# Two attention layers and a mixture of experts: expert weights moved ahead in the transfer queue, new instruction orders, value products issued four at a time

### Which function is being tuned?

```python
q = _ln(latents, sa_ln_g, sa_ln_b)
x = latents + _mha(q, q, sa_in_w, sa_in_b, sa_out_w, sa_out_b)
qc = _ln(x, ca_q_ln_g, ca_q_ln_b)
kv = _ln(tokens, ca_kv_ln_g, ca_kv_ln_b)
x = x + _mha(qc, kv, ca_in_w, ca_in_b, ca_out_w, ca_out_b)
# _mha: softmax(q k^T / sqrt(8)) v per head, then the output projection
# mixture of experts:
h = _ln(x, ln_g, ln_b)
vals, idx = top_k(h @ rw.T + rb, 2)
gates = softmax(vals)
h1 = gelu(einsum('nd,efd->enf', h, fc1_w) + fc1_b[:, None, :], approximate=False)
eo = einsum('enf,edf->end', h1, fc2_w) + fc2_b[:, None, :]
return x + (eo[idx, arange(N)[:, None], :] * gates[..., None]).sum(1)
```

### Which lines change?

- `load_w2` of all eight experts and the first two `load_w1` stand at the head of the second part of SyncE's list; before, they stood behind the transfers of the first context keys. The other `load_w1` move ahead of the cross queries' transfers.
- All `cut_w1` on GpSimd move ahead: the first two directly behind `first_parts("sc", 1)`, the last ahead of unit 4's rows; before, they stood between the rows of units 3 and 7.
- The second batch's context (its statistics, normalization, transpose, keys and values) is worked at the start, beside the first's; `split("kc", 1)` stands among the maxima of unit 2 in place of unit 6, so it is no longer directly ahead of `split("cc", 1)` in the order in which `low` is used.
- `times_v`, four products a call, is issued mostly alone; before, always in twos. In TensorE's list the 48 calls stand in 24 runs without another step between them before, and in 40 after.
- The orders of all five lists and of the two `misc` banks follow from this; no function is altered, and the arithmetic is the same.

The diff, cut to the lists of transfers and GpSimd and to parts of VectorE's and TensorE's (ScalarE's list changes in the same way):

```diff
@@ -47,11 +47,10 @@
 
 
 
-BANKS = """xT.0 sq.0.0 sq.0.1 xT.1 sk.0.0 sc.1 sk.0.1 vs.0 vs.1 cT.0 cv.0 kc.0 m.0 m.1 m.2 oT.0.0.0 oT.0.0.1 m.3 aT.0.0
-op.0.0 yT.0 cq.0.0 cq.0.1 cT.1 oT.0.1.0 cv.1 oT.0.1.1 kc.1 aT.0.1 op.0.1 m.4 yT.1 cc.1 m.5 m.6 m.7 m.8 m.9
-oT.1.0.0 oT.1.0.1 aT.1.0 op.1.0 m.10 wT.0 m.11 rt.0 gT.0 bb.0 oT.1.1.0 oT.1.1.1 aT.1.1 op.1.1 wT.1 rt.1 gT.1
-bb.1"""
-SPLITS = """sq.0.1 sc.1 sk.0.1 kc.0 cq.0.1 kc.1 cc.1"""
+BANKS = """xT.0 sk.0.1 sq.0.0 sq.0.1 xT.1 sk.0.0 vs.1 sc.1 cT.0 vs.0 cv.0 kc.0 cT.1 m.0 cv.1 kc.1 m.1 m.2 oT.0.0.1 oT.0.0.0
+aT.0.0 op.0.0 m.3 yT.0 cq.0.0 cq.0.1 m.4 oT.0.1.0 oT.0.1.1 aT.0.1 op.0.1 m.5 yT.1 cc.1 m.6 m.7 m.8 m.9 m.10
+oT.1.0.0 oT.1.0.1 aT.1.0 op.1.0 m.11 wT.0 rt.0 gT.0 bb.0 oT.1.1.0 oT.1.1.1 aT.1.1 op.1.1 wT.1 rt.1 gT.1 bb.1"""
+SPLITS = """sk.0.1 sq.0.1 sc.1 kc.0 kc.1 cq.0.1 cc.1"""
@@ -63,7 +62,7 @@
 
 
 
-SPREAD = (("cc", 1), ("kc", 0), ("kc", 1), ("sc", 1))
+SPREAD = (("kc", 0), ("kc", 1), ("sc", 1), ("cc", 1))
@@ -319,15 +318,15 @@
             def load_w2(e):
                 sp.dma_start(w2_sb[:, e], w2[:, e]).then_inc(ld_w2, 16)
 
-            set_q(0, 0, 1, 0); set_q(0, 0, 1, 1); set_q(0, 0, 1, 2); set_q(0, 0, 1, 3); store("sc", 1, 0); store("sc", 1, 1)
-            store("sc", 1, 2); store("sc", 1, 3); store("sc", 1, 4); store("sc", 1, 5); spread("sc", 1, 0)
-            spread("sc", 1, 1); spread("sc", 1, 2); spread("sc", 1, 3); spread("sc", 1, 4); store("kc", 0, 0)
-            store("kc", 0, 1); store("kc", 0, 2); spread("kc", 0, 0); load_w2(0); load_w1(0); load_w1(1); load_w2(1)
-            load_w2(2); load_w2(3); load_w2(4); load_w2(5); load_w2(6); load_w2(7); set_q(1, 0, 1, 0); load_w1(2)
-            set_q(1, 0, 1, 1); set_q(1, 0, 1, 2); load_w1(3); set_q(1, 0, 1, 3); store("kc", 1, 0); store("kc", 1, 1)
-            load_w1(4); store("kc", 1, 2); load_w1(5); store("cc", 1, 0); store("cc", 1, 1); spread("kc", 1, 0)
-            store("cc", 1, 2); spread("cc", 1, 0); spread("cc", 1, 1); spread("cc", 1, 2); load_w1(6); spread("cc", 1, 3)
-            load_w1(7)
+            load_w2(0); load_w2(1); load_w2(2); load_w2(3); load_w2(4); load_w2(5); load_w2(6); load_w2(7); load_w1(0)
+            load_w1(1); set_q(0, 0, 1, 0); set_q(0, 0, 1, 1); set_q(0, 0, 1, 2); set_q(0, 0, 1, 3); store("sc", 1, 0)
+            store("sc", 1, 1); store("sc", 1, 2); store("sc", 1, 3); store("sc", 1, 4); store("sc", 1, 5)
+            spread("sc", 1, 0); store("kc", 0, 0); store("kc", 0, 1); load_w1(2); spread("sc", 1, 1); spread("sc", 1, 2)
+            spread("sc", 1, 3); store("kc", 1, 0); store("kc", 1, 1); spread("sc", 1, 4); store("kc", 0, 2)
+            spread("kc", 0, 0); load_w1(3); store("kc", 1, 2); spread("kc", 1, 0); load_w1(4); load_w1(5); load_w1(6)
+            load_w1(7); set_q(1, 0, 1, 0); set_q(1, 0, 1, 1); set_q(1, 0, 1, 2); set_q(1, 0, 1, 3); store("cc", 1, 0)
+            store("cc", 1, 1); store("cc", 1, 2); spread("cc", 1, 0); spread("cc", 1, 1); spread("cc", 1, 2)
+            spread("cc", 1, 3)
             out_t = out.rearrange("(t p) d -> p t d", p=128)
@@ -420,18 +419,18 @@
             power("x", 1)
             nc.gpsimd.memset(v_self[:, :, :, :, DH:DH + 1], 1.0).then_inc(v_ones["vs"], 1)
             nc.gpsimd.memset(v_cross[:, :, :, :, DH:DH + 1], 1.0).then_inc(v_ones["cv"], 1)
-            add_self_bias(); first_parts("sq", 0, 1); power("c", 0); norm_context(0, 0); norm_context(0, 1)
-            first_parts("sc", 1); first_parts("sk", 0, 1); first_parts("kc", 0); set_max_rows(0, 0); set_max_rows(0, 1)
+            add_self_bias(); first_parts("sk", 0, 1); power("c", 0); norm_context(0, 1); first_parts("sq", 0, 1)
+            norm_context(0, 0); power("c", 1); norm_context(1, 1); norm_context(1, 0); first_parts("sc", 1); cut_w1(0)
+            cut_w1(1); first_parts("kc", 0); set_max_rows(0, 0); set_max_rows(0, 1); first_parts("kc", 1)
             set_max_rows(0, 2); set_max_rows(0, 3); set_max_rows(1, 0); set_max_rows(1, 1); set_max_rows(1, 2)
-            set_max_rows(1, 3); power("c", 1); set_max_rows(2, 0); set_max_rows(2, 1); zero_max_rows(0, 0)
-            norm_context(1, 0); set_max_rows(2, 2); set_max_rows(2, 3); set_max_rows(3, 0); zero_max_rows(0, 1)
-            power("y", 0); set_max_rows(3, 1); set_max_rows(3, 2); set_max_rows(3, 3); add_cross_bias(0); norm_context(1, 1)
-            first_parts("cq", 0, 1); zero_max_rows(1, 0); zero_max_rows(1, 1); cut_w1(0); cut_w1(1); first_parts("kc", 1)
-            set_max_rows(4, 0); set_max_rows(4, 1); power("y", 1); add_cross_bias(1); cut_w1(2); cut_w1(3)
-            first_parts("cc", 1); set_max_rows(5, 0); set_max_rows(5, 1); cut_w1(4); cut_w1(5); set_max_rows(6, 0)
-            set_max_rows(6, 1); cut_w1(6); cut_w1(7); set_max_rows(7, 0); set_max_rows(7, 1); set_max_rows(8, 0)
-            set_max_rows(8, 1); set_max_rows(9, 0); set_max_rows(9, 1); set_max_rows(10, 0); power("w", 0)
-            set_max_rows(10, 1); set_max_rows(11, 0); set_max_rows(11, 1); power("w", 1)
+            set_max_rows(1, 3); cut_w1(2); zero_max_rows(0, 0); cut_w1(3); zero_max_rows(0, 1); set_max_rows(2, 0)
+            set_max_rows(2, 1); set_max_rows(2, 2); power("y", 0); set_max_rows(2, 3); set_max_rows(3, 0); cut_w1(4)
+            set_max_rows(3, 1); set_max_rows(3, 2); first_parts("cq", 0, 1); set_max_rows(3, 3); add_cross_bias(0)
+            cut_w1(5); cut_w1(6); zero_max_rows(1, 0); cut_w1(7); set_max_rows(4, 0); set_max_rows(4, 1)
+            zero_max_rows(1, 1); power("y", 1); set_max_rows(5, 0); add_cross_bias(1); set_max_rows(5, 1)
+            first_parts("cc", 1); set_max_rows(6, 0); set_max_rows(6, 1); set_max_rows(7, 0); set_max_rows(7, 1)
+            set_max_rows(8, 0); set_max_rows(8, 1); set_max_rows(9, 0); set_max_rows(9, 1); set_max_rows(10, 0)
+            set_max_rows(10, 1); power("w", 0); set_max_rows(11, 0); set_max_rows(11, 1); power("w", 1)
@@ vector engine @@
...
-            norm_latents(0); norm_latents(1); split_direct("sq", 0, 0, 0); split_direct("sq", 0, 0, 1); split("sq", 0, 1)
-            context_stats(0); split_direct("sk", 0, 0, 0); split_direct("sk", 0, 0, 1); maxima(0); maxima(1); maxima(2)
-            maxima(3); maxima(4); maxima(5); split("sc", 1); split("sk", 0, 1); maxima(6); maxima(7); negmax_split(0)
-            maxima(8); maxima(9); maxima(10); maxima(11); maxima(12); maxima(13); maxima(14); maxima(15); maxima(16)
-            negmax_split(1); maxima(17); maxima(18); maxima(19); maxima(20); split("kc", 0); maxima(21); maxima(22)
-            maxima(23); negmax_split(2); context_stats(1); maxima(24); maxima(25); maxima(26); maxima(27); maxima(28)
...
-            maxima(39); maxima(40); negmax_split(4); maxima(41); take("op", 0, 1); maxima(42); maxima(43); maxima(44)
-            maxima(45); norm_rows(0, 1); maxima(46); maxima(47); maxima(48); negmax_split(5); split("kc", 1); maxima(49)
-            maxima(50); maxima(51); maxima(52); maxima(53); split("cc", 1); maxima(54); maxima(55); negmax_split(6)
-            maxima(56); maxima(57); maxima(58); maxima(59); maxima(60); maxima(61); maxima(62); maxima(63); maxima(64)
...
+            norm_latents(0); norm_latents(1); context_stats(0); split_direct("sq", 0, 0, 0); split_direct("sq", 0, 0, 1)
+            context_stats(1); split("sk", 0, 1); split("sq", 0, 1); split_direct("sk", 0, 0, 0); split_direct("sk", 0, 0, 1)
+            maxima(0); maxima(1); maxima(2); maxima(3); maxima(4); split("sc", 1); maxima(5); maxima(6); maxima(7)
+            negmax_split(0); maxima(8); maxima(9); maxima(10); maxima(11); maxima(12); maxima(13); split("kc", 0)
+            maxima(14); maxima(15); negmax_split(1); maxima(16); maxima(17); maxima(18); maxima(19); maxima(20)
+            split("kc", 1); maxima(21); maxima(22); maxima(23); negmax_split(2); maxima(24); maxima(25); maxima(26)
+            maxima(27); take("oT", 0, 0, 1); take("oT", 0, 0, 0); maxima(28); maxima(29); maxima(30); maxima(31)
...
+            maxima(49); maxima(50); maxima(51); norm_rows(0, 1); maxima(52); maxima(53); maxima(54); maxima(55)
+            negmax_split(6); maxima(56); maxima(57); split("cc", 1); maxima(58); maxima(59); maxima(60); maxima(61)
+            maxima(62); maxima(63); negmax_split(7); maxima(64); maxima(65); maxima(66); maxima(67); maxima(68); maxima(69)
...
@@ tensor engine @@
-            fill("xT", 0); fill("sq", 0, 0); fill("sq", 0, 1); fill("xT", 1); fill("sk", 0, 0); fill("sc", 1); pass1(0)
-            pass1(1); pass1(2); fill("sk", 0, 1); pass1(3); fill("vs", 0); pass1(4); pass1(5); fill("vs", 1); fill("cT", 0)
-            pass1(6); pass1(7); pass1(8); fill("cv", 0); fill("kc", 0); pass1(9); pass1(10); fill("m", 0); pass1(11)
-            pass1(12); pass1(13); pass1(14); pass2(0); pass1(15); pass2(1); pass2(2); pass1(16); pass1(17); pass2(3)
-            pass1(18); pass2(4); pass1(19); fill("m", 1); pass2(5); pass1(20); pass2(6); pass1(21); times_v(0); times_v(1)
```

(120 more changed lines are left out.)

22 lines of the change are left out of this document (3 added, 19 removed).

### What did one profiled run look like?

The page is one execution under the profiler, slowest core; times in us unless marked ns, Lnnn a source line. Parts: engine busy times, 40 slices in busy tenths (PEclk is TensorE's granted clock), DMA queues, the critical chain, the costliest instruction groups (busy, mean ns, idle before and its releaser), DMA issues.

```text
span 205.0 us, 3664 instructions
## 1 busy us (share of the span) xinstructions
PE 176.5 (86%) x1252; PEld 126.9 (62%) x1252; DVE 116.9 (57%) x292; ACT 114.5 (56%) x230; POOL 74.6 (36%) x123
## 2 busy tenths in 40 slices
PE   6648986599989897966858999999999999999994
PEld 5325964456535463433324566553699999899993
DVE  2488597388844999938637879871022345222122
ACT  4951344178678433743326857798666529574630
POOL 2334608067988887954309412421000010000000
PEclk9999999799999999995799999999999999999999
DMA  5931123422990023336150000000000000100000
GB/s 166 293 119 49 28 90 116 129 91 63 367 333 8 0 83 96 118 95 250 43 156 24 0 5 0 0 3 0 3 0 0 3 0 2 30 0 3 0 0 26
DMA packets 9874, 14.30 MB, mean 70 GB/s; under 512 B 1232, under 2 KB 5976, under 8 KB 9592
## 3 DMA queue, kind: packets, MB, share of 16 engines
q1 hardware_dynamic: 9152, 13.71, 20.3%
q10 hardware_dynamic: 704, 0.36, 0.8%
HBM read 10.66 MB, written 3.67 MB: 70 GB/s over the span
## 4 chain that ended last, share of the span: by engine, by line
PE 52%; DVE 16%; DMA 13%; ACT 7%; issue 5%; POOL 3%; SPq 1%; ACTq 1%; DVEq 0%; POOLq 0%
PE s L784 31%; PE avp L784 13%; DVE negmax L598 6%; PE misc L784 5%; DMA q_place_cc<-low 4%; DMA k_rows<-low 3%; DVE q_op L656 3%; DMA k_rows_self<-low 3%; DVE own_part L639 2%; DMA k_self<-k_rows_self 2%; DMA w_sb<-w_dram 2%; ACT probs L508 2%; ACT q_op L490 2%; DVE low L618 1%; PE misc L831 1%
## 5 line engine op out<-in xcount | busy, mean ns | idle before, releaser
L598 DVE TENSOR_REDUCE negmax<-s 128x1 f32<-128x512 f32 (+1 forms) x96 | 61.1, 684 | 18.7 <-PE s L784 18.6
L498 ACT ACTIVATE probs<-s 128x512 f32<-128x512 f32 x96 | 53.5, 594 | 30.9 <-PE s L784 30.0
L386 POOL TENSOR_SCALAR q_op<-negmaxT,col 8x256 fp32r<-8x256 f32 x64 | 30.1, 481 | 28.6 <-ACT negmaxT L486 28.6
L784 PE MATMUL s<-k_cross,q_op 128*128 128x512 f32 x64 | 26.9, 458 | 8.3 <-DVE negmax L598 4.3
L508 ACT ACTIVATE probs<-s,col 128x256 f32<-128x256 f32 x64 | 24.8, 484 | 13.5 <-PE s L784 10.9
L784 PE MATMUL s<-q_op,k_cross 128*128 128x512 f32 x64 | 27.0, 453 | 1.9 <-POOL q_op L386 1.4
L784 PEld LDWEIGHTS s<-k_cross,q_op 128*128 128x128 f32 x64 | 12.2, 197 | 16.8 <-issue 10.6
L343 POOL TENSOR_TENSOR rstd<-veps,mhalf 128x2 f32<-128x2 f32 (+1 forms) x8 | 6.3, 791 | 37.2 <-DVE veps L577 37.0
L784 PE MATMUL s<-k_self,q_op 128*128 128x256 f32 x64 | 14.9, 345 | 5.7 <-issue 3.9
L784 PEld LDWEIGHTS s<-q_op,k_cross 128*128 128x128 f32 x64 | 11.8, 194 | 11.7 <-ACT probs L498 6.0
L784 PE MATMUL s<-wT_hi,w_hi 128*128 128x256 f32 x64 | 18.9, 295 | 0.0
(11 more groups left out here) (102 smaller groups left out, 254.6 us busy)
## 6 DMA issues: line engine op xcount, KB each, us to landing
w_sb<-w_dram SPq DMA_DIRECT2D x16, 256.0 KB, 6.1
k_cross<-k_rows SPq DMA_DIRECT2D x2, 1024.0 KB, 5.8
k_rows<-part SPq DMA_DIRECT2D x4, 256.0 KB
pw<-proj_dram SPq DMA_DIRECT2D x3, 256.0 KB, 5.6
c_sb<-ctx_in_dram SPq DMA_DIRECT2D x2, 256.0 KB, 7.5
k_self<-k_rows_self SPq DMA_DIRECT2D x1, 512.0 KB, 3.3
k_rows<-low SPq DMA_DIRECT2D x2, 256.0 KB
q_op<-q_rows SPq DMA_DIRECT2D x8, 48.0 KB
```

What stands on the lines that cost most here:

```text
L386: nc.gpsimd.tensor_scalar(q_op[0:MAX_ROWS, b, groups[gi], j, :], negmaxT[:, u % 2, L * gi:L * (gi + 1)].bitcast(F32), col[0:MAX_ROWS, MAX_ ...
L498: nc.scalar.activation(probs[:, n % NP_TILES, :], s2[:, n % S2_BANKS, :], ACT.Exp, scale=SCALE).then_inc(probs_ready, 1)
L598: nc.vector.tensor_reduce(dst, scores, AXX, ALU.max, negate=True).then_inc(s1_read, 1)
L784: return nc.tensor.matmul(dst, lhsT, rhs, start=start, stop=stop)
```

### How long did it take before?

| what | value |
|---|---|
| time, median of 3 runs | 208.04 us (207.4 to 208.13) |
| profiled execution, its own time | 206.79 us |
| span of that execution in the profile | 205.0 us |
| TensorE matmul busy | 176.5 us (86%) |
| VectorE busy | 116.9 us (57%) |
| ScalarE busy | 114.5 us (56%) |
| GpSimd busy | 74.6 us (36%) |
| GpSimd on one piece of `cut_w1` in the chain of waits (L393, L395) | 0.63 us and 1.28 us |
| moved by DMA over the span | 14.30 MB, mean 70 GB/s |

### Did it help?

Slower: a run takes 2.9% more time than it did.

The changed kernel takes 214.12 us (median of 4 runs, 212.83 to 216.11) against 207.72 us for the kernel before, a ratio of 1.0289 (95% interval 1.0232 to 1.0346): 2.9% slower, where 201.5 us was forecast. Some executions of a kernel fall into a slower state; ratios leave these out and medians do not, so a ratio differs a little from the quotient of the medians. The profiled execution took 216.11 us, 2.0 us above the median, with a span of 214.3 us. So the profile is read here for where time is lost, and the amounts of gain and loss are taken from the timed runs.

What follows compares the result with a forecast made beforehand. TensorE, nearly full in the later stretches, sets the end; only its earlier waits and lower clock can be saved. 6 + 2.5 - 2.1 = 6.4 us saved of 208.04; forecast 201.5 us, between 196.5 and 207.0, chance of faster 0.77.

Steps and rivals of the forecast that it cites:

- 6 of 9.2 us saved at the switch to the second batch's cross attention: Around that switch TensorE idles 7.1 us and loses 2.1 us to a lower clock; 6 us of these 9.2 counted as saved.
- some fifty: Number of maxima by which the change was said to bring the rest of the context keys forward.
- 2.5 us saved at the self projections: TensorE's 4.3 us idle between 30 and 40 us should shrink by about 2.5 us, more second products standing before its reader.
- GpSimd's eight cuts eat the gain: Eight cuts, 15 us, ahead of unit 4's rows on busy GpSimd hold the second products: 209.5 us; chance of slower overall 0.15.
- Sixteen more switches to value products cost 2.1 us: On TensorE, each switch from score to value products costs 0.13 us; 16 more of them cost 2.1 us.

### Why was the prediction wrong?

**The main cause.** The change brought the second batch's context keys and the expert weights forward into the stretch from 38 to 70 us, where they opened three waits that lie side by side: TensorE waited for the self queries of the second batch, VectorE for the one buffer through which the rests go (what is left of keys and queries after the cut to float32r), GpSimd for a weight load. All three hang on one in-order queue of transfers. Any one of them was enough to keep most of the time: with one taken away the kernel took 214.1 to 214.8 us, with two 210.5 to 215.5 us. Only with all three gone did the time fall, to 202.94 us, 11 us below the changed kernel (214.12 us) and 2.2% below the kernel before.

**The step that failed.** The prediction priced the moved work at its new place with GpSimd's cuts alone; what the early stores, loads and splits do to the steps next to them it put at nothing. So it counted 2.5 us saved at the stall of the second batch's self projections, from the products put ahead of their reader, and overlooked the transfers put ahead of the read. TensorE's gap there grew from 3.94 to 8.12 us, and behind it stood the two other waits.

**The three waits, each with its number.**
- The queue: two key stores and a weight load were issued between the read of the self keys and the first read of the self queries. That read was issued at 40.63 us in place of 34.21, and TensorE went on at 50.30 us in place of 38.37: 9.7 us after the issue, where the kernel before took 4.2 us. With the reads put ahead of the stores TensorE went on at 42.54 us, 4.3 us after the issue (38.24 us) and with no gap directly before.
- The shared buffer: VectorE's split of the second batch's context keys waits until the rest of the first batch's is stored, in both kernels; in the changed one only 7 row maxima lie between the two splits in VectorE's list, in place of 28. The first batch's rest landed at 58.7 us, before the change at 49.6 us. While TensorE itself was late this wait showed as 0.5 us; with the reads ahead it was 11.5 us. With the reads ahead and the weights late, a buffer of its own for the second batch's rest removed the wait and took 11.0 us off the whole time.
- GpSimd: the fourth weight load stood in the queue behind that same landing, and the cut of it stood in GpSimd's list ahead of the maxima rows that the second batch's self attention needs. With the two other waits gone GpSimd waited 10.54 us for the load and TensorE 14.82 us for GpSimd.

About the first wait, the Trainium skill ("DMA: Bandwidth & Descriptors", section "Queues, rings and completion order") says that each DMA engine consumes the descriptors of one queue in ring order. The traces agree: 9.7 us behind other transfers, 4.2 and 4.3 us without them.

**Point by point.**
- "6 of 9.2 us saved at the switch to the second batch's cross attention": the mechanism was right, the size too large. VectorE's wait of 4.0 us there, for the key rest to leave the buffer, did go. But the trip of the cross queries still left TensorE a gap of 4.65 us, and 5.35 us of work ran at a granted clock of 0.70, by estimate 1.6 us lost: 6.3 us of the 9.2 remained, so about 3 were saved. The keys were brought forward by 28 maxima, not by "some fifty".
- "2.5 us saved at the self projections": wrong in sign, as said above. The reason given was half right: seven second products in place of three stood before the reader, and once the reads were put ahead they covered its wait.
- "GpSimd's eight cuts eat the gain", named as the way to be slower: half right. GpSimd's busy time hardly changed (74.3 us against 74.6); it was not the 15 us of cutting but the wait for a load in front of a cut that held it, and that was one wait of three.
- "Sixteen more switches to value products cost 2.1 us": the price for one holds in the trace, a call alone 0.55 us and two together 0.98 us, so 2 x 0.55 - 0.98 = 0.12 us for a switch. But with the calls put back in twos the kernel took 215.13 us, no less than 214.12, so the cost did not show in the whole time; where it was hidden was not traced. The Trainium skill ("TensorEngine Tiling (Array Packing)", section "Key Properties") says that a change of tiling mode drains TensorE; no run here shows whether that is what the 0.12 us are.
- With the three waits removed the kernel took 202.94 us, near the 201.5 us of the prediction. That does not confirm its sum: this is another kernel, with an added buffer and part of the change undone, and the gap at the cross queries is still 4.51 us in it.

**Lost to the clock.** After the gap of 8.1 us TensorE's granted clock was 0.50 from 50 to 56 us, the lower of its two levels (1.2 GHz). TensorE was busy for 5.70 of these 6 us, work that would take an estimated 2.9 us less at full clock, so the gap cost more than its length.

**What stays open.** The order of the queue alone, all else as changed, gave 2.4 to 3.5 us back (210.59 us); how much of the rest is the shared buffer and how much the later landing was not separated. The kernel before was not run with an own buffer for the second batch's rest, which might remove its own wait of 4.0 us; so how much of the 2.2% comes from the change and how much from the buffer is not shown. A wait of the same kind remains: the split of the first batch's context keys, moved ahead, waits for the rest of the self projections, 2.35 us in the changed kernel and 3.92 us in the fastest one, and TensorE idles 1.86 and 3.38 us behind it. The read of the self keys was itself issued 4.3 us later than before (38.01 us against 33.73), so part of the delay arose ahead of the three waits; the reason was not tried. Why the granted clock fell between 10 and 30 us in some executions of the changed kernel, in others less, was not tried either.

### What carries over to other kernels?

When work is moved earlier, follow every in-order list that it enters, the transfer queue included, and ask at the new place what then stands directly ahead of it and behind it, and which single buffer they share. The chain of waits shows one path; where several waits end within a few microseconds of each other, undoing one can show nothing, and a part is cleared of blame only when the others are undone with it. A run of every combination of the suspected edits (a factorial) settles that: here no edit alone gave anything, of the pairs one gave 3.6 us and two nothing, and all three together gave 11 us.
